# Moving the value projection, the output buffers and one exponential in a fused attention kernel

### What does this kernel compute?

```python
q = einsum('oc,bcn->bon', wq, xf) + bq[:, None]      # 128 x 4096, likewise k and v
energy = einsum('bci,bcj->bij', q, k)
attn = softmax(energy, axis=-1)
out = einsum('bcj,bij->bci', v, attn)
x1 = einsum('oc,bcn->bon', wo, out) + bo[:, None] + xf
# second layer: four groups of 128 channels, each with its own 128x128 matrix wc
y = gelu(x1 + grouped(x1, wc), approximate=False)
```

### What does the change do?

- V of key tiles 0 and 1 is projected in slot 1, between the scores of pair 1 and P.V of pair 0; V of tile 2 in slot 2 ahead of the scores; V of tile 3 in slot 4 behind P.V. Before, tile 0 was in slot 2 ahead of the scores and tiles 1 to 3 behind P.V in slots 3, 4 and 5.
- The first two y parts are written to half of `odd_nat` and half of `max_sb` instead of `x_raw` (the last period keeps `x_raw`). The next x is loaded right after the slots, ahead of the stores of y. ACT and DVE get the waits that go with the new buffers.
- In the first image the second layer reads x from `xs_hi`, loaded from a copy of x in DRAM that the kernel makes chunk by chunk, instead of from `x_raw`.
- ACT makes the full exponential of tile 0 (`p_ps`) right after the upper part of tile 0, ahead of the upper part of tile 1.

```diff
-        y_buf = [x_raw[:, 0, :], x_raw[:, 1, :], stage_hi[:, :].bitcast(fp32), stage_lo[:, :].bitcast(fp32)]
+        y_buf = [odd_nat[:, 0, :], max_sb[:, 1, :], stage_hi[:, :].bitcast(fp32), stage_lo[:, :].bitcast(fp32)]
+        y_buf_tail = [x_raw[:, 0, :], x_raw[:, 1, :], y_buf[2], y_buf[3]]
...
-        V_AT = 2
+        V_AHEAD_VALUES = (0, 1)
+        V_AHEAD_SCORES = (2,)
+        V_LATE = {4: (3,)}
...
             def load_xk(g):
                 n = g + CHUNKS
+                if g:
+                    sp.wait_ge(vx_ready, n)
+                    sp.wait_ge(xs_lo_done, CT * n)
                 for c in range(CT):
                     sp.dma_start(x_raw[:, c, :], x_part(n, c)).then_inc(xk_loaded[c], 16)
...
+                if g < CHUNKS:
+                    sp.dma_start(x0_dram[g], x_v[:, 0, :, g * QC:(g + 1) * QC]).then_inc(x0_copied, 16)
...
             def layer2(c, raw, to):
                 if raw:
-                    pe.matmul(to, M_nat[:, c, :], x_raw[:, c, :], start=True, stop=False)
+                    pe.matmul(to, M_nat[:, c, :], xs_hi[:, c, :].bitcast(fp32), start=True, stop=False)
...
# PE, period
-                    if project and p == V_AT:
-                        for c in range(CT):
-                            pe.wait_ge(xk_loaded[c], 16 * (g + 1))
-                        pe.wait_ge(q_lo_done, n)
-                        if y:
-                            pe.wait_ge(y_saved, START + CT * (g - 1))
-                        project_v(0, x_raw, w_ps)
+                    if project and p == 2:
+                        for k in V_AHEAD_SCORES:
+                            project_v(k, x_raw, w_ps)
...
                         scores(p, g + 1)
                     if p:
+                        if project and p == 1:
+                            for c in range(CT):
+                                pe.wait_ge(xk_loaded[c], 16 * (g + 1))
+                            pe.wait_ge(q_lo_done, n)
+                            if y:
+                                pe.wait_ge(y_saved, START + CT * (g - 1))
+                            for k in V_AHEAD_VALUES:
+                                project_v(k, x_raw, w_ps)
...
                         values(p - 1, g)
-                    if project and V_AT < p < V_AT + PT:
-                        project_v(p - V_AT, x_raw, w_ps)
+                    if project and p in V_LATE:
+                        for k in V_LATE[p]:
+                            project_v(k, x_raw, w_ps)
...
# ACT, exponentials
                     act.activation(even_hi[:, 0, :], s_sb[:, 0, 0, :], ACT.Exp)
+                    exp_tile(0, 0, 0, g, first)
...
+                    if p == 1 and not first:
+                        act.wait_ge(y_stored[0], 16 * (g - 1))
                     act.activation(odd_nat[:, p // 2 % 2, :], s_sb[:, p, 1, :], ACT.Exp).then_inc(expn_done, 1)
...
                 if y:
+                    act.wait_ge(natsum_done, CHUNKS * (g + 1) - 1)
                     for c in range(CT - 1):
+                        if c == 1:
+                            act.wait_ge(max_folded, g + 2)
                         layer2(c, g - 1, y_buf[c], y_ps[c], not project)
...
# DVE, running_max of pair 0
+                    if y_of is not None:
+                        dve.wait_ge(y_stored[1], 16 * y_of)
```

More of the change, by code:

```diff
@@ L48, in attention_conv_kernel @@
               for part in ("nat", "hi", "lo")]
+    x0_dram = nc.dram_tensor("x0_scratch", [CHUNKS, P, CT, QC], fp32, kind="Internal").ap()
     vn_dram = nc.dram_tensor("v_nat_scratch", [G, P, P], fp32, kind="Internal").ap()
@@ L158, in attention_conv_kernel @@
         xs_spilled = sem("xs_spilled")
+        x0_copied = sem("x0_copied")
         m_split_hi = sem("m_split_hi")
@@ L207, in attention_conv_kernel @@
         LOADS2 = 2 + CT
-        V_AT = 2
+        V_AHEAD_VALUES = (0, 1)
+        V_AHEAD_SCORES = (2,)
+        V_LATE = {4: (3,)}
+        XS_HI_AT = 2
         V_OUT_AT = 5
@@ L213, in attention_conv_kernel @@
         Q_OUT_AT = 13
-        Y_LOAD_AT = 10
         XS_OUT_AT = 9
@@ L310, in load_xs @@
                     sp.wait_ge(y_ready, CT * (m - 1) + c + 1)
+                if m < CHUNKS:
+                    sp.wait_ge(x0_copied, 16 * (m + 1))
+                    sp.dma_start(xs_hi[:, c, :].bitcast(fp32), x0_dram[m, :, c, :]).then_inc(xy_loaded[c], 16)
+                    return
                 sp.dma_start(xs_hi[:, c, :].bitcast(fp32), xs_dram[0][m, :, c, :]).then_inc(xy_loaded[c], 16)
                 sp.dma_start(xs_lo[:, c, :].bitcast(fp32), xs_dram[1][m, :, c, :]).then_inc(xy_loaded[c], 16)
[L314 to L324, removed]
             def load_xk(g):
                 n = g + CHUNKS
+                if g:
+                    sp.wait_ge(vx_ready, n)
+                    sp.wait_ge(xs_lo_done, CT * n)
                 for c in range(CT):
-                    if g == 1:
-                        sp.wait_ge(vx_ready, n)
-                        sp.wait_ge(xs_lo_done, CT * (n - 1) + c + 1)
                     sp.dma_start(x_raw[:, c, :], x_part(n, c)).then_inc(xk_loaded[c], 16)
-            def load_xy(m):
-                for c in range(CT):
[L338 to L341, removed]
             def store(m, c, of):
@@ L352, in period @@
                 n = g + CHUNKS
-                if g < 2:
+                if g == 0:
                     load_xk(g)
+                if g < CHUNKS:
+                    sp.dma_start(x0_dram[g], x_v[:, 0, :, g * QC:(g + 1) * QC]).then_inc(x0_copied, 16)
                 if t == 0 and g:
@@ L359, in period @@
                 for p in range(PAIRS):
-                    if 0 < g <= CHUNKS and p == Y_LOAD_AT:
-                        load_xy(g - 1)
-                    if g > CHUNKS and project and p in XS_IN_AT:
+                    if g and project and p in XS_IN_AT:
                         for c in XS_IN_AT[p]:
@@ L385, in period @@
                     sp.dma_start(x_last_lo.bitcast(fp32), xs_dram[1][g]).then_inc(x_last_loaded, 16)
[L386 to L389, removed]
+                y_of = y_buf if g < G - 1 else y_buf_tail
+                if g < G - CHUNKS - 1:
+                    load_xk(g + 1)
                 if g:
-                    store(g - 1, 0, y_buf[0])
+                    store(g - 1, 0, y_of[0])
                 if g + 2 < G:
@@ L394, in period @@
                 if g:
[L395 to L407, removed]
+                    for c in range(1, CT):
+                        store(g - 1, c, y_of[c])
             def load_weights(i, w):
@@ L766, in exp_hi, with exp_tile @@
                     act.activation(odd_hi[:, :], s_sb[:, p, 0, :], ACT.Exp)
+            def exp_tile(p, i, h, g, first):
+                if not first or i >= 2:
+                    act.wait_ge(sums_done, TILES * g + i - 1)
+                elif i == 0:
+                    act.wait_ge(v_lo_done, CHUNKS)
+                    act.wait_ge(q_lo_done, CHUNKS)
+                act.activation(p_ps[:, i % 2, :], s_sb[:, p, h, :], ACT.Exp).then_inc(exps_done, 1)
             def exp_whole(p, g, first):
                 for i, h in tiles(p):
[L770 to L775, removed]
+                    if i:
+                        exp_tile(p, i, h, g, first)
                 if p % 2:
@@ L810, in period @@
                         split_a(g - 1)
-                    if project and V_AT <= p < V_AT + CT:
-                        c = p - V_AT
+                    if project and XS_HI_AT <= p < XS_HI_AT + CT:
+                        c = p - XS_HI_AT
                         act.wait_ge(xk_loaded[c], 16 * (g + 1))
@@ L833, in period @@
                     for c in range(CT):
-                        layer2(c, g - 1, y_buf[c], y2_ps[c], not project)
+                        layer2(c, g - 1, y_buf_tail[c], y2_ps[c], not project)
                     return
@@ L1018, in new_values, with running_max @@
                    .then_inc(v_lo_done, 1)
-            def running_max(p, m):
+            def running_max(p, m, y_of=None):
                 dve.wait_ge(s_saved, PAIRS * m + p + 1)
                 if p == 0:
+                    if y_of is not None:
+                        dve.wait_ge(y_stored[1], 16 * y_of)
                     dve.tensor_copy(max_sb[:, :, :], s_ps[:, 0, :, :]).then_inc(max_done, 1)
@@ L1087, in period @@
                     if p and ahead:
-                        running_max(p - 1, g + 1)
+                        running_max(p - 1, g + 1, None if first else g - 1)
                     if project and p - 1 == V_OUT_AT:
```

### What does the profiler show before the change?

The page is one execution under the profiler, slowest core; times in us unless marked ns, Lnnn a source line. Parts: engine busy times, 40 slices in busy tenths (PEclk is TensorE's granted clock), DMA queues, the critical chain, the costliest instruction groups (busy, mean ns, idle before and its releaser), DMA issues.

```text
span 2105.6 us, 31713 instructions
## 1 busy us (share of the span) xinstructions
PE 2048.8 (97%) x8908; PEld 1553.3 (74%) x8908; DVE 1827.8 (87%) x2397; ACT 1774.0 (84%) x2622; POOL 1711.1 (81%) x959
## 2 busy tenths in 40 slices
PE   8999999999999999999999999999999999999997
PEld 7877777777777777777777777777777776777764
DVE  3378889888888888888988898888898999999997
ACT  4477889888889888889888888888888888888886
POOL 3378888988889888889887789888889888888884
PEclk9999999999999999999999999999999999999999
DMA  5212332324553334443456432344454422222212
GB/s 185 81 56 93 130 138 88 120 77 150 197 192 107 111 117 150 158 145 106 145 184 204 159 126 99 102 158 149 163 171 160 152 70 70 70 70 70 70 42 98
DMA packets 130661, 259.51 MB, mean 123 GB/s; under 512 B 15024, under 2 KB 34480, under 8 KB 124208
## 3 DMA queue, kind: packets, MB, share of 16 engines
q1 hardware_dynamic: 130608, 258.80, 37.1%
HBM read 134.22 MB, written 124.52 MB: 123 GB/s over the span
## 4 chain that ended last, share of the span: by engine, by line
PE 71%; DVE 12%; issue 9%; ACT 5%; DMA 2%; POOL 1%; SPq 1%; ACTq 0%; DVEq 0%; POOLq 0%
PE s_ps L479 8%; PE s_ps L480 8%; PE s_ps L481 8%; PE pv_ps L530 7%; PE pv_ps L479 6%; PE pv_ps L480 6%; PE pv_ps L481 6%; DVE sum_sb L1049 4%; PE w_ps L510 4%; PE w_ps L479 3%; PE w_ps L481 3%; PE w_ps L480 3%; DVE max_sb L1026 3%; DVE even_lo L1041 3%; PE s_ps L552 1%
## 5 line engine op out<-in xcount | busy, mean ns | idle before, releaser
L928 POOL TENSOR_TENSOR s_sb<-s_sb,max_all 128x1024 f32<-128x1024 f32 x474 | 1136.0, 2418 | 0.0
L1026 DVE TENSOR_TENSOR max_sb<-s_ps,max_sb 128x1024 f32<-128x1024 f32 x480 | 583.1, 1215 | 36.7 <-ACT s_sb L744 30.2
L744 ACT ACTIVATE s_sb<-s_ps 128x1024 f32<-128x1024 f32 x512 | 526.2, 1028 | 91.0 <-PE s_ps L481 38.3
L1049 DVE TENSOR_TENSOR sum_sb<-p_ps,sum_sb 128x512 f32<-128x512 f32 x736 | 499.2, 678 | 0.0
L479 PE MATMUL s_ps<-q_hi,k_lo 128*128 128x512 f32 x1024 | 487.0, 476 | 10.2 <-DVE max_sb L1023 5.3
L775 ACT ACTIVATE p_ps<-s_sb 128x512 f32<-128x512 f32 x768 | 435.7, 592 | 1.7 <-DVE sum_sb L1049 1.7
L481 PE MATMUL s_ps<-q_hi,k_hi 128*128 128x512 f32 x1024 | 402.7, 393 | 0.0
L480 PE MATMUL s_ps<-q_lo,k_hi 128*128 128x512 f32 x1024 | 402.5, 393 | 0.0
L1041 DVE TENSOR_TENSOR even_lo<-p_ps,even_hi 128x512 fp32r<-128x512 f32 x512 | 348.7, 681 | 59.5 <-ACT p_ps L775 59.4
L914 POOL TENSOR_TENSOR rsum_all<-odd_nat,rsum_all 128x512 f32<-128x512 f32 x224 | 294.9, 1316 | 106.8 <-ACT odd_nat L779 106.8
L479 PEld LDWEIGHTS s_ps<-q_hi,k_lo 128*128 128x128 f32 x1024 | 192.6, 188 | 109.4 <-issue 36.2
(11 more groups left out here) (175 smaller groups left out, 3191.7 us busy)
## 6 DMA issues: line engine op xcount, KB each, us to landing
x_raw<-in_x_dram SPq DMA_DIRECT2D x128, 256.0 KB, 5.4
xs_hi_scratch<-xs_hi SPq DMA_DIRECT2D x24, 1024.0 KB, 4.4
xs_lo_scratch<-xs_lo SPq DMA_DIRECT2D x24, 1024.0 KB, 7.2
xs_hi<-xs_hi_scratch SPq DMA_DIRECT2D x92, 256.0 KB, 4.9
xs_lo<-xs_lo_scratch SPq DMA_DIRECT2D x92, 256.0 KB, 5.8
out_dram<-x_raw SPq DMA_DIRECT2D x62, 256.0 KB, 3.5
q_hi_scratch<-stage_hi SPq DMA_DIRECT2D x31, 256.0 KB, 2.2
q_lo_scratch<-stage_lo SPq DMA_DIRECT2D x31, 256.0 KB, 2.6
```

The source lines that it names most:

```text
L744: act.activation(s_sb[:, p, :, :], s_ps[:, p % 2, :, :], ACT.Copy).then_inc(s_saved, 1)
L928: pool.tensor_tensor(s_sb[:, p, :, :], s_sb[:, p, :, :], max_all[:, None, :].broadcast_to([P, 2, QC]), ALU.subtract)\
L1026: dve.tensor_tensor(max_sb[:, :, :], s_ps[:, p % 2, :, :], max_sb[:, :, :], ALU.max)\
L1049: dve.tensor_tensor(sum_sb[:, :], p_ps[:, i % 2, :], sum_sb[:, :], ALU.add)\
```

### How long did it take before?

| | value |
|---|---|
| time, median of 3 | 2106.74 us (2106.42 to 2106.96) |
| time of the profiled execution | 2107.38 us |
| its span | 2105.6 us |
| mean granted clock of PE | 0.997 |
| PE busy | 2048.8 us, 97% |
| DVE busy | 1827.8 us, 87% |
| ACT busy | 1774.0 us, 84% |
| POOL busy | 1711.1 us, 81% |
| in the chain that ended last: PE | 71% |
| DVE | 12% |
| issue | 9% |
| ACT | 5% |
| DMA | 2% |

### What was expected?

The prediction took PE, busy for 97% of the span, to bound the kernel. From 2106.7 us it took 0.75 x 27 us (up to 24 from gaps, perhaps 3 from exponentials): about 2086 us, 2076 to 2101 in 8 of 10 cases.

### What happened to the run time?

New time over old: 1.0079, so slower.

The changed kernel takes 2124.20 us (median of 4 runs, 2120.91 to 2125.39); the kernel before, beside it, takes 2106.85 us (4 runs, 2106.42 to 2107.72). The ratio is 1.0079, 95% interval 1.0064 to 1.0093: slower by about 17 us.

The account below looks back on a forecast made before the run.

Parts of the forecast that it names:

- the two gaps of PE in slot 1: Slot 1: 0.40 us lost before P.V, 0.39 us before tile 1, restarts some 0.10 us each; about 1.0 us a projecting period.
- PE bounds the kernel where the change acts: Whole kernel: PE is busy for 97% of the span, so covering both gaps gives up to 24 us over 24 projecting periods.
- a quarter off would pay for ACT and DVE: Period's end: DVE (87% busy) and ACT (84%) must follow a PE 1 us sooner; a quarter is taken off for waits.
- the new buffers and the earlier load of x cost nothing: New buffers and earlier x load: said that they should cost nothing, with no us set against the gain.
- the move of V costs nothing at the start: Slot 1 of period 0: the prediction gave no separate term for the start; V counted as independent work PE does anyway.
- the exponential of tile 0 first is worth 3 us in the 7 periods without a projection: Periods without a projection: tile 0's full exponential comes one exponential, 0.55 us, earlier; perhaps 3 us together.
- The way to the slower side that was named: Three V projections ahead of pair 2's scores delay ACT and DVE 0.9 us in 24 periods: about 2128 us; slower 0.07.

### Why was the prediction wrong?

The forecast was 2086 us, 2076 to 2101; the kernel took 2124.2 us against 2106.85 us. In short: the gain did not come because ACT is as full as PE in the half of the period where the gaps were filled, and the 17 us were lost because the new order of the loads brings q late (10.8 us by the trace, and putting q's load first brought 13.6 us back) and because V in slot 1 has to wait for x in period 0 (5 us). The step that failed for the gain is that PE alone bounds the kernel there; the one that failed for the loss is that the earlier load of x costs nothing.

**That V would fill the two gaps of PE in slot 1, about 1.0 us in each projecting period: right for the gaps, though only half of it is V's doing.** In the period shown, V starts 0.23 us after the scores, and P.V of both tiles runs without a wait. The wait for the rests of the exponentials fell from 21.9 to 13.4 us in all, but it is 13.8 us with V back in its old slots too. There the new order of the exponentials has closed the first of the two gaps by itself. With V ahead the wait that is left in these periods stands elsewhere, at P.V of pair 6, 27.6 us into the period.

**That PE bounds the kernel where the change acts, so that filled gaps shorten the period: wrong, and this is why no gain came.** In the first half of a projecting period PE and ACT need the same time: from the first exponential on, ACT was busy for 28.51 of 29.50 us before and 28.51 again with V ahead. With the load order repaired and V late in period 0, V stood ahead in 23 periods, and they took 63.45 us as against 63.43 us before; with V put back in its old slots in that kernel they took 63.43 us. Leaving out three quarters of V from the kernel before, 2.7 us of PE's work a period, changed nothing (63.45 us), where leaving out three quarters of K, 2.1 us of work in slots 7 to 9, took 1.05 us off. Only when ACT's copies of x were cut from 512 to 64 columns did the change show: 62.40 us a period with V ahead, and 62.15 us with POOL's subtractions cut as well. The subtractions of POOL cut alone, with V ahead, gave 63.43 us. The cuts on ACT and POOL in the kernel before, without the change, gave 63.28 us. The 1.0 us was sized well, since with both cuts V ahead and the new order of the exponentials are worth 1.1 us a period together, but it was not to be had here.

**That a quarter off would pay for ACT and DVE, which had 84% and 87% busy: the wrong kind of allowance.** These are averages over stages with different limits. ACT's room lies where it waits for PE later in the period, in slots 9 to 15, and between periods. Leaving out three quarters of K, in slots 7 to 9, made the kernel before 30.1 us faster. A page of the Trainium skill, Perfetto Trace Analysis, "Optimization Strategy", says that a kernel can have several regimes between which the most contended engine changes; this trace agrees, with ACT busy for 28.51 of 29.50 us in the first half and for 22.23 of the next 25.70 us. The same page of the Trainium skill, "Identifying the Most-Contended Engine", calls PE's busy share no good measure of how near it is to its roofline, since pipelined instructions look smaller in a trace. Here the share misled in its own way: PE was given 29.03 busy of 29.50 us in a stretch where 2.7 us of its work could go without making the period shorter.

**That the new buffers and the earlier load of x cost nothing: right for the buffers, wrong for the load, and the load is the main cause of the slower time.** With the buffers kept, q first and V in its old slots the kernel took 2105.10 us, ratio 0.9990. Placing the whole 1 MB of x ahead of the load of q made q_lo land after 4.9 us instead of 3.7 us, and PE waited 9.3 us for it instead of 1.2 us. From the 9th to the 24th reciprocal the changed kernel lost 10.8 us (from 6.0 us behind to 16.8 us), 6.6 us of it in three periods at the change of an image, where q is issued latest in both kernels. In one of these the clock also fell to 1.2 GHz for 3.4 us, at the end of the longest wait for q (2.6 us). With nothing changed but q's load put first, the ratio to the kernel before fell from 1.0079 to 1.0013, and the kernel took 2110.63 us. The arrival of q had no term in the sum at all.

**That the move of V costs nothing at the start: not looked at, and wrong by 5 us.** The first x of period 0 had been loaded just in time for slot 2. In slot 1 PE waited 4.2 us for it, and ran at the lower clock until 5.5 us behind the wait. With q first and V in its old slots in period 0 alone the kernel took 5.0 us less than with q first alone (2105.59 against 2110.63 us).

**That the exponential of tile 0 first is worth 3 us in the 7 periods without a projection: wrong.** They last 56.7 us in both kernels. The trace shows where it goes: in such a period the new order takes away one of the two waits of P.V in slot 1, 0.24 us as shown, and the wait of PE for the running maximum of DVE, some 15 us into the period, grows from 0.34 to 0.76 us. Over the whole kernel that wait has gone from

```profile
PE s_ps L479 <- DVE max_sb L1026: 3.5, 8, 1.1
```

to 6.4 us in 8 times. No run took this part alone, so what sets the pace of DVE there is not shown.

**The way to the slower side that was named, delays to ACT and DVE in every period from the three projections ahead of the scores, is not what happened.** The time came out near its 2128 us for another reason, by chance: with q first, V ahead (in all periods but the first) and V in its old slots take the same time, 2105.59 and 2105.10 us.

What stays open is how exactly the difference at the start is made up. The clock of the changed kernel was also low in one short stretch (mean 0.81 from 81 to 90 us), before anything of the change acts; 9 us at a mean of 0.81 are 1.7 us of clock lost, by estimate. The same stretch is low in 5 of the 11 profiled kernels, one of them the kernel before with a quarter of V, so it is not of the change, and it blurs what single traces say of the start: in the traces the kernel with V late in period 0 is 7.0 us ahead of the one with q first alone at the first reciprocal, in the medians of 10 runs 5.0 us.

### What carries over to other kernels?

A gap on the engine that is 97% busy is worth its length only if no other engine is full over the same stretch. Take the busy time of every engine by stage, from the gap to the next point where the engines wait for each other, and not over the span. Then test the candidates, as busy time does not name the one: POOL was busy for all of the 29.50 us here, and shortening it alone changed nothing, while shortening ACT (28.51 us) did. When two engines tie, shortening either one measures as next to nothing, so a change that "does nothing" may still be one half of a gain: here 0.0 and 0.15 us a period apart and 1.3 us together. A wait that shrinks in a list of sums is no proof that the time was won: compare the period's length, and look where the wait went. And when a large load is moved to an earlier place in a queue, write down for each transfer that it now overtakes who waits for it and how much room it had.

### What did the runs show of the hardware that was not expected?

A matmul of 128x512 is shown as 0.39 us busy and the next one starts 0.23 us behind it, so a wait of up to 0.16 us at a matmul can stay hidden in the busy time: in the kernel before, P.V of tile 1 started 0.62 us behind the matmul before it, 0.39 us late, and its row shows a wait of 0.23 us. In the run with a quarter of V the three rows of waits that grew have 27.8 us more than the same rows before (58.5 against 30.7 us), while some 65 us of PE's work (2.7 us in each of 24 periods) had gone and the kernel was only 5 us faster. The chain of waits says little where two engines tie: PE's share of it was 71% before, 41% after the change, and 77% with V ahead and ACT and POOL shortened, while PE's busy share stayed at 97 to 98%. One late transfer at the start, a wait of 4.2 us with a spell of lower clock around it, cost about 5 us. The 256 KB of q_lo took 4.9 us to land with up to 1 MB of x issued ahead, where they took 3.7 us with at most half of it ahead (medians of 31 loads).
